# Tree walk on GpSimd during the cross attention, and the first tree's low weight parts on VectorE

## The chip, the cores and the metric

One Trainium2 chip, one of its cores. The metric is the device time of one execution in microseconds (us); lower is better. Kernel and change are compared by the median of several executions.

## The reference

A transformer block in float32 on `x` [2, 1024, 512] with a context [2, 2048, 384]:

```
x = x + cross_attention(layernorm(x), ctx)          # LN on both sides, Wq, Wk, Wv, Wo
n = layernorm(x)                                    # 2048 tokens
for each of three trees (k, v, q):                  # depth 4: 15 nodes, 16 leaves
    cur = 0
    4 times: cur = 2*cur + 1 + (n . node_w[cur] + node_b[cur] >= 0)
    leaf = cur - 15
    out = relu(n @ w1[leaf] + b1[leaf]) @ w2[leaf] + b2[leaf]      # 512 -> 64 -> 512
x = x + softmax(q k^T / sqrt(512)) v
```

Each token takes one leaf of each tree, so the kernel sorts the tokens by leaf (the router) and computes only the leaf that was taken.

## The kernel before

The engines run programs of their own, ordered by semaphores; every queue is in order. Four stages follow each other.

**Cross attention** (up to about 480 us). 16 tiles of 128 tokens, in a software pipeline written by hand: step n scores tile n, weighs tile n-1 and ends tile n-2. Of the end, TensorE does `turn_z`, `project_out`, `turn_norm` and `score_nodes` (L841: 45 node scores of a tile, 15 for each tree), VectorE `residual`, `measure_mid`, `norm_mid` (x_norm, L1489) and `nodes` (L1495, adds the node bias into `node_scores`), ScalarE `z_hi` and `norm_T` (L1152), and GpSimd `tail` (x_resb L1818, zT_lo L1820), `x_root` and `mid_root` (both L450: the root of a variance). x_norm waits for mid_root. SyncE stores both results of a tile and, behind the last scores, starts the loads of the first tree's weights: w1 beside tile 14, w2 (L642) beside tile 15.

**Router** (to about 537 us). All on VectorE after the last tile's nodes, one dependent instruction behind the other (`then` waits for each). `right` (L1606) compares all 720 scores of a partition with zero; L1613 to L1617 walk the four levels into a one-hot of the leaf for all 48 (tree, tile) pairs; L1619 to L1623 make fp16 copies and sums of two and four tiles. TensorE then counts, by products with a matrix of ones and a triangular one, the tokens ahead of each token in its leaf (L952, L954: 15 products). L1637 to L1660 turn the counts into leaf starts and each token's slot, for all trees at once; `one_hots(f)` (L1666 to L1671) and `find_slots(f)` (L963, on TensorE) invert this into the list of tokens by slot, and `table(f)` (L1677) writes it as `slot_index`. L1685 to L1691 find the leaf of each tile of slots. Beside this, ScalarE rounds the first tree's w2 to its high part (L1231: 8 casts, 64x2048 each), and the low part w2_lo = w2_raw - w2_hi is made in four pieces of four leaves, one by VectorE (L1632, put ahead of its wait for the ranks), three by GpSimd (L1883), which after that clears the slot buffers (L1888).

**The walk over the leaves** (to about 768 us). For each tree 31 tiles of 128 slots in `walk`: step m gathers tile m by GpSimd (L1917, an indirect DMA from `norm_rows` by `slot_index`), TensorE transposes it (L985), does the first layer of tile m-1 (L993) and the second of tile m-2 (L1003, L1004). ScalarE copies the leaf's w1 (L1241) and the transposed rows (L1246), VectorE makes `hidden_T` (L1713), hT (L1717, L1719) and takes the result out (L1725), and SyncE stores it (L679) from one of four buffers. Between the steps the next tree's w2 is split, two leaves in four steps (L1214, L1215 and L1747). SyncE's order at a tree's start is: wait for all three tables, load the next tree's b2 and b1 (L632, L634) and its first four leaves of w2 (L652), store tiles 0 and 1, wait for b2's two parts and place them (L658, `place_b2`), then store from tile 2 on. Steps 0 to 6 are written out, 7 to 30 are a loop of four steps a turn, and the last two are written out.

In tree 0, `one_hots(2)` is put into step 1 of VectorE, and `table(1)`, `table(2)` and the next tree's b2_lo into step 2.

**Self attention** (the rest).

Of the kernel before, what the change touches and what calls it, by code (L numbers as in the profile page):

```python
# [42 lines left out]
def build(nc, x, ctx, ln1_g, ln1_b, ln2_g, ln2_b, Wq, bq, Wk, bk, Wv, bv, Wo, bo, trees, out):  # L43
# [32 lines left out]
    with top:  # L76
# [11 lines left out]
        node_scores = sb("node_scores", [P, NT, F * NODES])  # L88
# [25 lines left out]
        node_bias = sb("node_bias", [P, F * NODES])  # L114
        c_raw = [sb(f"c_raw{i}", [P, DC]) for i in range(4)]
# [89 lines left out]
        right = sb("right", [P, FT, NODES])  # L205
        reach = [sb(f"reach{k}", [P, FT, 2 ** k]) for k in range(1, 5)]
        onehot = reach[3]
        onehot_h = sb("onehot_h", [P, F, (NT + 1) * LEAVES], F16)
        pairs = sb("pairs", [P, F, (NT + 1) * LEAVES], F16)
        fours = sb("fours", [P, F, (NT + 1) * LEAVES], F16)  # L210
        before = sb("before", [P, P], F16)
        ones_h = sb("ones_h", [P, P], F16)
# [7 lines left out]
        part_i = sb("part_i", [P, 2 * FT], I32)  # L220
        part = sb("part", [P, 2 * FT])
        iota_i = sb("iota_i", [P, P], I32)
        iota_f = sb("iota_f", [P, P])
        token_i = sb("token_i", [P, NT], I32)
        token_f = sb("token_f", [P, NT])
# [5 lines left out]
        leaf_m = sb("leaf_m", [P, F * HI_PAD])  # L231
        route_scope.close()
# [122 lines left out]
        onehots_ready = sem("onehots_ready")  # L355
# [96 lines left out]
        def walk(engine, step, n0, split_leaf=None, key_tile=None):  # L452
# [24 lines left out]

        W2_IN = 16
# [49 lines left out]
        def _(sp):  # L528
# [118 lines left out]
            cross_rows(NT - 1, False, first_w2)  # L647
# [66 lines left out]
        def _(pe):  # L714
# [1255 lines left out]
```

## Time and profile before

| | us |
|---|---|
| median of 3 executions | 989.24 (988.16 to 991.31) |
| profiled execution | 990.41, of it 988.4 in the span of the core |
| TensorE busy | 888.2 (90%) |
| VectorE, ScalarE, GpSimd busy | 579.7, 365.1, 261.0 |

The profile is of one execution; its times count from the start of the span. An engine's line gives the instruction, the operands' names and shapes, and in brackets how long the engine had been idle and what released it. Spans of an instruction hold the time in which it was held up after it had been issued.

### The profile page before, as it was taken

What the parts mean: (1) busy time and instruction counts of PE and PEld (TensorE: products, weight loads), DVE (VectorE), ACT (ScalarE), POOL (GpSimd) and SP (SyncE); (2) the same over time, 40 slices, a digit from 0 to 9 for tenths busy, and PEclk for the clock granted to TensorE, in tenths of its full rate; (3) what the DMA queues carried; (4) which work ended last, traced back from release to release, by engine and by line L of the source; (5) the groups of instructions that cost most, each with busy time, mean ns of one, the idle gap of its engine ahead of it and who ended that gap; (6) DMA issues with size and microseconds to landing.
All of it is one profiled execution on the core that took longest, in us unless ns stands there. A gap on an engine that the chain in (4) does not pass through costs nothing.

```text
span 988.4 us, 17512 instructions
## 1 busy us (share of the span) xinstructions
PE 888.2 (90%) x4901; PEld 737.8 (75%) x4902; DVE 579.7 (59%) x1234; ACT 365.1 (37%) x708; POOL 261.0 (26%) x294
## 2 busy tenths in 40 slices
PE   5889999999889999999722899999999599999998
PEld 4467999999778999998612676777777478888886
DVE  3874555555775544544388788788688334443332
ACT  2443222222342222222161577677566223322221
POOL 0440111112153111111173343444554232210000
PEclk8999999999999999999855899899999799999999
DMA  6431111111351111103501685795775333322211
GB/s 246 144 101 39 59 58 58 54 54 60 119 170 43 44 42 42 42 32 117 130 13 42 195 271 181 209 278 178 218 225 180 99 101 101 105 79 66 64 59 53
DMA packets 62891, 108.10 MB, mean 109 GB/s; under 512 B 10792, under 2 KB 27326, under 8 KB 62854
## 3 DMA queue, kind: packets, MB, share of 16 engines
q1 hardware_dynamic: 51574, 82.45, 25.6%
q0 software_dynamic: 11280, 25.20, 9.5%
q8 instruction: 18, 0.29, 0.1%
q14 instruction: 19, 0.16, 0.0%
HBM read 82.23 MB, written 36.96 MB: 121 GB/s over the span
## 4 chain that ended last, share of the span: by engine, by line
PE 79%; DVE 9%; issue 4%; DMA 3%; ACT 2%; POOL 1%; SPq 1%; ACTq 1%; DVEq 0%; POOLq 0%
PE pT L993 8%; PE pZ L422 7%; PE pZ L423 7%; PE pZ L424 7%; PE pS L422 7%; PE pS L424 7%; PE pS L423 7%; PE pS L985 4%; PE pS L1003 3%; PE pT L788 3%; PE pS L1004 2%; PE pE L841 1%; DVE c_norm L1414 1%; PE pT L1045 1%; PE pE L422 1%
## 5 line engine op out<-in xcount | busy, mean ns | idle before, releaser
L1917 POOL DMA_INDIRECT x_slot<-norm_rows,slot_index x93 | 94.3, 1014 | 119.9 <-PE pS L985 92.1
L993 PE MATMUL pT<-x_slotT,w_leaf 128*64 128x128 f32 x744 | 105.7, 287 | 2.9 <-ACT x_slotT L1246 2.9
L993 PEld LDWEIGHTS pT<-x_slotT,w_leaf 128*64 128x64 f32 x744 | 82.5, 141 | 19.3 <-issue 13.7
L422 PE MATMUL pZ<-ctx_hi,PT_hi 128*128 128x384 f32 x256 | 90.0, 351 | 0.0
L423 PE MATMUL pZ<-ctx_lo,PT_hi 128*128 128x384 f32 x256 | 86.8, 339 | 0.0
L424 PE MATMUL pZ<-ctx_hi,PT_lo 128*128 128x384 f32 x256 | 86.7, 339 | 0.0
L422 PE MATMUL pS<-ctxT_hi,q_hi 128*128 128x512 f32 x192 | 80.1, 417 | 1.3 <-DVE q_lo L1398 1.3
L424 PE MATMUL pS<-ctxT_hi,q_lo 128*128 128x512 f32 x192 | 76.1, 396 | 0.0
L423 PE MATMUL pS<-ctxT_lo,q_hi 128*128 128x512 f32 x192 | 76.0, 396 | 0.0
L1439 DVE TENSOR_TENSOR PT_lo<-pT,PT_hi 128x512 fp32r<-128x512 f32 x64 | 44.1, 691 | 50.0 <-ACT PT_hi L1138 49.9
L1138 ACT CAST PT_hi<-pT 128x512 fp32r<-128x512 f32 x64 | 37.3, 586 | 89.3 <-PE pT L788 89.3
L1725 DVE COPY y_slot<-pS 128x512 f32<-128x512 f32 x93 | 64.3, 692 | 5.5 <-PE pS L1004 2.8
L985 PE MATMUL pS<-ident,x_slot 128*128 128x128 f32 x372 | 59.5, 285 | 6.0 <-DMA x_slot<-norm_rows,slot_index 6.0
L985 PEld LDWEIGHTS pS<-ident,x_slot 128*128 128x128 f32 x372 | 47.6, 147 | 20.7 <-issue 9.5
L1241 ACT COPY w_leaf<-w 128x257 f32 x93 | 37.9, 408 | 62.3 <-DVE tile_leaf L1691 26.6
L1003 PE MATMUL pS<-w_hi,hT 128*128 x93 | 47.2, 507 | 9.3 <-DVE hT L1719 4.8
L422 PE MATMUL pS<-kT_hi,sq_hi 128*128 128x512 f32 x128 | 53.8, 420 | 1.6 <-DVE sq_lo L1759 1.6
L1246 ACT COPY x_slotT<-pS 128x512 f32<-128x512 f32 x93 | 53.9, 580 | 1.3 <-PE pS L985 1.2
L1820 POOL TENSOR_TENSOR zT_lo<-zT,zT_hi 128x384 fp32r<-128x384 f32 x16 | 16.2, 1015 | 137.2 <-ACT zT_hi L1148 137.2
L422 PE MATMUL pZ<-v_hi,sPT_hi 128*128 128x512 f32 x128 | 51.3, 401 | 1.0 <-DVE sPT_lo L1764 1.0
L424 PE MATMUL pS<-kT_hi,sq_lo 128*128 128x512 f32 x128 | 50.9, 398 | 0.0
L423 PE MATMUL pS<-kT_lo,sq_hi 128*128 128x512 f32 x128 | 50.8, 397 | 0.0
(257 smaller groups left out, 2021.0 us busy)
## 6 DMA issues: line engine op xcount, KB each, us to landing
slot_rows<-y_slot SPq DMA_DIRECT2D x93, 256.0 KB
c_raw<-in_ctx_dram SPq DMA_DIRECT2D x80, 192.0 KB, 2.7
x_raw<-in_x_dram SPq DMA_DIRECT2D x16, 256.0 KB, 2.7
x_res<-in_x_dram SPq DMA_DIRECT2D x16, 256.0 KB, 2.8
mid_rows<-x_mid SPq DMA_DIRECT2D x16, 256.0 KB, 2.0
norm_rows<-x_norm SPq DMA_DIRECT2D x16, 256.0 KB, 2.0
mid_tile<-mid_rows SPq DMA_DIRECT2D x16, 256.0 KB, 2.7
out_dram<-out_tile SPq DMA_DIRECT2D x16, 256.0 KB, 2.0
```

The source lines that it names most:

```text
L422: pe.matmul(dst, left[0], right[0], start=first, stop=False)
L423: pe.matmul(dst, left[0], right[1], start=False, stop=False)
L424: return pe.matmul(dst, left[1], right[0], start=False, stop=last)
L985: last = pe.transpose(bank(q % 2)[:, k * P:(k + 1) * P], x_slot[q][:, k * P:(k + 1) * P], ident[:, :])
L993: last = pe.matmul(pT[q][0:HID, 0:P], w1_leaf[q][:, k * HID:(k + 1) * HID], x_slotT[q][:, k * P:(k + 1) * P], start=k == 0, stop=k == KD - 1)
L1003: pe.matmul(bank(2 + q), hT[q][:, :], w2_hi[f % 2][:, ds(leaf, 1), :], start=True, stop=False)
L1138: nc.scalar.copy(PT_hi[:, j * BANK:(j + 1) * BANK], pT[j % 2][:, :]).then_inc(PT_hi_ready, 1)
L1241: nc.scalar.copy(w1_leaf[q][:, :], w1[f % 2][:, ds(leaf, 1), :]).then_inc(w1_leaf_ready, 1)
L1246: nc.scalar.copy(x_slotT[q][:, :], bank(q)).then_inc(slotT_ready, 1)
L1439: nc.vector.tensor_tensor(PT_lo[:, cols], pT[j % 2][:, :], PT_hi[:, cols].bitcast(F32), ALU.subtract).then_inc(PT_ready, 1)
L1725: v.tensor_copy(y_slot[q][:, :], bank(2 + q % 2)).then_inc(y_ready, 1)
L1917: g.indirect_dma_start(out=x_slot[q][:, :], out_offset=None, in_=norm_rows, in_offset=bass.IndirectOffsetOnAxis(ap=slot_index[:, j + f * H ...
```

## The change

- VectorE's `nodes` compares the scores in PSUM with `node_limit` (minus the bias) and writes the 45 decisions of a tile in fp16 (`right`). GpSimd walks the three trees for each tile (`follow_paths`): eight small instructions, two for each level and the last two into `onehot_h`, all but the first pair one behind the other, and a ninth that adds to a running sum over tiles (`earlier`). It is put, for tile e-1, between `tail(e)` and `mid_root(e)`; the last tile's comes alone at the end.
- GpSimd's constants for the router are made at the start of the kernel. VectorE's L1606 to L1623 are gone. TensorE ranks by two products a tree.
- The first tree's w2 is loaded ahead of w1, right behind the last scores; half of its high part is cast by ScalarE ahead of `norm_T` of the last tile. Its low part is all VectorE's: leaves 0 to 7 ahead of the wait for the ranks, 8 to 15 behind `one_hots(1)`. TensorE waits for it leaf by leaf.
- From the ranks on, VectorE works by trees: `positions(f)` and `leaves_of(f)` take the place of the instructions for all. Trees 1 and 2 come later, in steps 1 to 3 of tree 0. Two instructions of the scan go.
- Tree 0's walk is written out to its end, without a loop. The next tree's b2 parts in tree 0 move from step 2 to step 7.

```diff
-            turn(0)
-            with engine.Fori(1, TQ - 1) as i:
+            written_out = TQ - 1 if n0 == 0 else 1
+            for i in range(written_out):
                 turn(i)
+            if written_out < TQ - 1:
+                with engine.Fori(written_out, TQ - 1) as i:
...
+                sp.dma_start(w2_raw[0][0:HID], trees[0]["w2"].rearrange("l h n -> h l n")).then_inc(w2_first_in, 16)
                 for k in range(4):
                     rows_w1(0, k)
 
-            def first_w2():
-                sp.dma_start(w2_raw[0][0:HID], trees[0]["w2"].rearrange("l h n -> h l n")).then_inc(w2_first_in, 16)
+            def first_b():
                 sp.wait_ge(z_filled, NT)
                 rows_b(0)
...
             pe.wait_ge(nodes_ready, NT)
             turn_b1(0)
 
-            pe.wait_ge(route_consts, 4)
-            W = (NT + 1) * LEAVES
-            pe.wait_ge(onehots_ready, 1)
+            pe.wait_ge(route_consts, 6)
+            pe.wait_ge(paths_ready, NT)
             for f in range(F):
-
-
-                for back in range(1, NT, 4):
-                    pe.matmul(bank(f)[:, back * LEAVES:W], ones_h[:, :], fours[:, f, 0:W - back * LEAVES],
-                              start=back == 1, stop=False, skip_group_check=True)
-                last = pe.matmul(bank(f)[:, 0:W], before[:, :], onehot_h[:, f, :], start=False, stop=True,
-                                 skip_group_check=True)
-            last.then_inc(ranks_filled, 1)
+                pe.matmul(bank(f)[:, 0:(NT + 1) * LEAVES], ones_h[:, :], earlier[:, f, :], start=True, stop=False)
+                pe.matmul(bank(f)[:, 0:(NT + 1) * LEAVES], before[:, :], onehot_h[:, f, :], start=False, stop=True
+                          ).then_inc(ranks_filled, 1)
...
+                    if f == 0 and m in (1, 2):
+                        pe.wait_ge(ranks_read, m + 1)
                     if not edge or m < SLOT_TILES:
                         turn_rows(m, q)
                     if not edge or 1 <= m <= SLOT_TILES:
                         first_layer(m - 1, (q + 1) % 2)
-                    if f == 0 and edge and m in (1, 2):
-                        find_slots(m)
+                    if f == 0 and m in (2, 3):
+                        find_slots(m - 1)
+                    if f == 0 and edge and 2 <= m < 2 + LEAVES:
+                        pe.wait_ge(w2_lo_ready, m - 1)
+                    if f > 0 and edge and m == 2:
+                        pe.wait_ge(w2_lo_ready, LEAVES * (f + 1))
                     if edge and m == 2:
-                        pe.wait_ge(w2_lo_ready, LEAVES * (f + 1))
                         pe.wait_ge(b2_placed, 32 * (f + 1))
...
+            def first_w2_high(leaves):
+                act.wait_ge(w2_first_in, 16)
+                act.wait_ge(z_filled, NT)
+                for l in leaves:
+                    nc.scalar.copy(w2_hi[0][0:HID, l:l + 4, :], w2_raw[0][0:HID, l:l + 4, :]).then_inc(w2_hi_ready, 4)
+                    nc.scalar.copy(w2_hi[0][HID:P, l:l + 4, :], w2_raw[0][0:HID, l:l + 4, :]).then_inc(w2_hi_ready, 4)
+
             def norm_T(e):
+                if isinstance(e, int) and e == NT - 1:
+                    first_w2_high(range(0, 8, 4))
...
             b2_high(0)
-            act.wait_ge(w2_first_in, 16)
-            act.wait_ge(z_filled, NT)
-            for l in range(0, LEAVES, 4):
-                for half in range(2):
-                    nc.scalar.copy(w2_hi[0][half * HID:(half + 1) * HID, l:l + 4, :], w2_raw[0][0:HID, l:l + 4, :]
-                                   ).then_inc(w2_hi_ready, 4)
...
-                    if edge and m == 2 and f + 1 < F:
+                    if edge and m == (7 if f == 0 else 2) and f + 1 < F:
                         b2_high(f + 1)
-                if f == 0:
-                    act.wait_ge(tile_leaf_ready, 1)
+                act.wait_ge(tile_leaf_ready, f + 1)
...
+            def first_w2_low(l, n):
+                dve.wait_ge(w2_hi_ready, 8 * ((l + n - 1) // 4 + 1))
+                nc.vector.tensor_tensor(w2_lo[0][0:HID, l:l + n, :], w2_raw[0][0:HID, l:l + n, :],
+                                        w2_hi[0][0:HID, l:l + n, :].bitcast(F32), ALU.subtract).then_inc(w2_lo_ready, n)
...
                 dve.wait_ge(nodes_filled, e + 1)
-                nc.vector.tensor_tensor(node_scores[:, ds(e, 1), :], pE[:, 0:F * NODES], node_bias[:, :], ALU.add
-                                        ).then_inc(nodes_ready, 1)
+                at_least(dve, path_step, e * PATH_STEPS)
+                nc.vector.tensor_tensor(right[:, :, :].rearrange("p f n -> p (f n)"), pE[:, 0:F * NODES],
...
-            dve.wait_ge(nodes_ready, NT)
-            then(v.tensor_scalar(right[:, :, :].rearrange("p (f t) n -> p t f n", f=F),
-                                 node_scores[:, :, :].rearrange("p t (f n) -> p t f n", f=F), 0.0, None, ALU.is_ge))
...
             dve.wait_ge(b1_turned, 1)
             v.tensor_copy(w1[0][:, :, KD * HID], pE[:, 0:LEAVES]).then_inc(b1_placed, 1)
-
-            dve.wait_ge(w2_hi_ready, 2 * 4)
-            v.tensor_tensor(w2_lo[0][0:HID, 0:4, :], w2_raw[0][0:HID, 0:4, :], w2_hi[0][0:HID, 0:4, :].bitcast(F32),
-                            ALU.subtract).then_inc(w2_lo_ready, 4)
-
-            dve.wait_ge(ranks_filled, 1)
+            then(v.tensor_scalar(tile_row[:, :], iota_f[:, 0:HI_PAD], float(P), None, ALU.mult))
+
+
+            first_w2_low(0, 4)
+            first_w2_low(4, 4)
+
...
+                v.tensor_tensor(place[:, f * NT:(f + 1) * NT, :], bank(f)[:, 0:NT * L].rearrange("p (t l) -> p t l", t=NT),
+                                base[:, f:f + 1, :].broadcast_to([P, NT, L]), ALU.add).then_inc(ranks_read, 1)
+
+            def positions(f):
+                own = slice(f * NT, (f + 1) * NT)
+                dve.wait_ge(ranks_read, f + 1)
+                then(v.tensor_tensor(place[:, own, :], place[:, own, :],
+                                     onehot_h[:, f, 0:NT * L].rearrange("p (t l) -> p t l", t=NT), ALU.mult))
+                then(v.tensor_reduce(pos[:, own], place[:, own, :], AX.X, ALU.add))
+                then(v.tensor_copy(token_slot[:, own], pos[:, own]))
+                v.tensor_single_scalar(part_i[:, 0, own], token_slot[:, own], P.bit_length() - 1, ALU.arith_shift_right)
+                then(v.tensor_single_scalar(part_i[:, 1, own], token_slot[:, own], P - 1, ALU.bitwise_and))
+                then(v.tensor_copy(part[:, :, own], part_i[:, :, own]))
...
+            def leaves_of(f):
+                own = slice(f * HI_PAD, (f + 1) * HI_PAD)
+                wide = [P, HI_PAD, L]
+                then(v.tensor_tensor(leaf_cmp[:, own, :], tile_row[:, :].rearrange("p (n a) -> p n a", a=1).broadcast_to(wide),
+                                     ends[:, f:f + 1, :].broadcast_to(wide), ALU.is_ge))
+                then(v.tensor_reduce(leaf_f[:, own], leaf_cmp[:, own, :], AX.X, ALU.add))
+                then(v.tensor_scalar(leaf_m[:, own], leaf_f[:, own], float(LEAVES - 1), None, ALU.min))
+                v.tensor_copy(tile_leaf[:, own], leaf_m[:, own]).then_inc(tile_leaf_ready, 1)
+            positions(0)
             one_hots(0)
+            leaves_of(0)
             table(0)
-            for f in range(F):
-                wide = [P, HI_PAD, LEAVES]
-                last = v.tensor_tensor(leaf_cmp[:, f * HI_PAD:(f + 1) * HI_PAD, :],
-                                       iota_f[:, 0:HI_PAD].rearrange("p (n a) -> p n a", a=1).broadcast_to(wide),
-                                       ends[:, f:f + 1, :].broadcast_to(wide), ALU.is_ge)
-            then(last)
-            then(v.tensor_reduce(leaf_f[:, :], leaf_cmp[:, :, :], AX.X, ALU.add))
-            then(v.tensor_scalar(leaf_m[:, :], leaf_f[:, :], float(LEAVES - 1), None, ALU.min))
-            v.tensor_copy(tile_leaf[:, :], leaf_m[:, :]).then_inc(tile_leaf_ready, 1)
+            positions(1)
             one_hots(1)
+            first_w2_low(8, 4)
+            first_w2_low(12, 4)
...
-                    if f == 0 and edge and m == 1:
+                    if f == 0 and m == 1:
+                        positions(2)
                         one_hots(2)
-                    if f == 0 and edge and m == 2:
+                    if f == 0 and m == 2:
                         table(1)
+                        leaves_of(1)
+                    if f == 0 and m == 3:
                         table(2)
+                        leaves_of(2)
                     if not edge or 2 <= m:
                         result(m - 2, (q + 2) % 4)
-                    if edge and m == 2 and f + 1 < F:
+                    if edge and m == (7 if f == 0 else 2) and f + 1 < F:
                         dve.wait_ge(b2_hi_ready, f + 2)
...
+            def follow_paths(e):
+                wait_apart(pool, nodes_ready, e + 1)
+                for k in range(4):
+                    if k < 3:
+                        wide = reach[k][:, :, :].rearrange("p f (n side) -> p f n side", side=2)
+                    else:
+                        wide = onehot_h[:, :, ds(e * LEAVES, LEAVES)].rearrange("p f (n side) -> p f n side", side=2)
+                    own = right[:, :, 2 ** k - 1:2 ** (k + 1) - 1]
+                    if k == 0:
+                        g.tensor_copy(wide[:, :, :, 1], own).then_inc(path_step, 1)
+                        g.tensor_scalar(wide[:, :, :, 0], own, -1.0, 1.0, ALU.mult, ALU.add).then_inc(path_step, 1)
+                        wait_apart(pool, path_step, e * PATH_STEPS + 2)
+                    else:
+                        g.tensor_tensor(wide[:, :, :, 1], reach[k - 1][:, :, :], own, ALU.mult).then_inc(path_step, 1)
+                        wait_apart(pool, path_step, e * PATH_STEPS + (2 * k + 1))
+                        g.tensor_tensor(wide[:, :, :, 0], reach[k - 1][:, :, :], wide[:, :, :, 1], ALU.subtract
+                                        ).then_inc(path_step, 1)
+                        wait_apart(pool, path_step, e * PATH_STEPS + (2 * k + 2))
+                g.tensor_tensor(earlier[:, :, ds(e * LEAVES + LEAVES, LEAVES)], earlier[:, :, ds(e * LEAVES, LEAVES)],
+                                onehot_h[:, :, ds(e * LEAVES, LEAVES)], ALU.add).then_inc(paths_ready, 1)
+                wait_apart(pool, paths_ready, e + 1)
...
             with pool.Fori(TQ - 1, NT - 3) as e:
                 tail(e)
                 x_root(e + 3)
+                follow_paths(e - 1)
                 mid_root(e)
             for e in range(NT - 3, NT):
                 tail(e)
+                follow_paths(e - 1)
                 mid_root(e)
-            pool.wait_ge(nodes_ready, NT)
+            follow_paths(NT - 1)
             pool.wait_ge(norm_stored, 16 * NT)
...
-            for l in range(4, LEAVES, 4):
-                pool.wait_ge(w2_hi_ready, 2 * (l + 4))
-                g.tensor_tensor(w2_lo[0][0:HID, l:l + 4, :], w2_raw[0][0:HID, l:l + 4, :],
-                                w2_hi[0][0:HID, l:l + 4, :].bitcast(F32), ALU.subtract).then_inc(w2_lo_ready, 4)
```

## Rows read from the trace of the kernel before

**Rows 1.** Busy time by stage: us, PE, PEld, DVE, ACT, POOL, granted clock, DMA share, GB/s.

```profile
300.00:480.00 180.00, 178.80 (x1020) 162.93 (x1019) 88.90 (x171) 46.18 (x72) 25.60 (x30) 1.00 0.16 53
...
497.60:537.30 39.70, 3.31 (x32) 2.48 (x33) 37.76 (x52) 13.37 (x8) 21.96 (x19) 0.50 0.04 8
```

**Rows 2.** Timeline of the router's first half: start us, duration us, instruction.

```profile
497.41 0.20 DVE L1495 TENSOR_TENSOR node_scores<-pE,node_bias 128x45 f32<-128x45 f32 x1 [3.82 <-PE pE L841]
499.29 1.26 POOL L1877 TENSOR_TENSOR b_lo<-b_raw,b_hi 16x512 fp32r<-16x512 f32 x1
499.38 1.39 DVE L1616 TENSOR_TENSOR reach<-reach,right 128x192 f32<-128x192 f32 x1
500.81 0.36 DVE L1617 TENSOR_TENSOR reach<-reach 128x192 f32<-128x192 f32 x1
503.62 14.00 POOL L1883 TENSOR_TENSOR w_lo<-w_raw,w_hi 64x2048 fp32r<-64x2048 f32 x3 [2.57 <-ACT w_hi L1231]
...
510.98 0.41 PE L954 MATMUL pS<-onehot_h,before 128*128 128x272 f16 x1
513.18 6.33 DVE L1627 CAST token_f<-token_i 128x16 f32<-128x16 int32 x1
517.57 1.91 POOL L1888 MEMSET x_slot<- 128x512 f32 x4
519.64 2.27 DVE L1632 TENSOR_TENSOR w_lo<-w_raw,w_hi 64x2048 fp32r<-64x2048 f32 x1
521.84 0.19 DVE L1637 TENSOR_SCALAR n_leaf<-pS 128x48 int32<-128x48 f32 x1
```

**Rows 3.** Timeline from the slot positions to the first table and gather.

```profile
525.31 0.96 DVE L1655 TENSOR_TENSOR place<-place,reach 128x768 f32<-128x768 f32 x1
528.08 0.69 DVE L1666 TENSOR_TENSOR hi_hot<-iota_f,part 128x512 f32<-128x512 f32 x1
531.85 0.59 PE L963 MATMUL pT<-hi_tok,lo_hot 128*128 128x32 f16 x16 [20.45 <-DVE lo_hot L1671]
532.58 1.89 DVE L1685 TENSOR_TENSOR leaf_cmp<-iota_f,scan 128x512 f32<-128x512 f32 x3
```

**Rows 4.** Timeline of tree 0's first tiles: a gather beside lo_hot, VectorE's hidden_T, SyncE.

```profile
538.05 2.28 DVE L1671 TENSOR_TENSOR lo_hot<-iota_f,part 128x2048 f16<-128x2048 f32 x1
539.31 1.89 POOL L1917 DMA_INDIRECT x_slot<-norm_rows,slot_index  x1 [0.30 <-issue]
...
549.00 0.70 SPq L652 DMA_DIRECT2D w_raw<-in_L_ffn_v_w_dram  x1
...
554.84 0.34 DVE L1713 TENSOR_SCALAR hidden_T<-pT,w_leaf 64x128 f32<-64x128 f32 x1 [1.19 <-PE pT L993]
555.42 0.61 ACT L1214 CAST w_hi<-w_raw 64x512 fp32r<-64x512 f32 x1
```

**Rows 5.** All of L1713 in tree 0: ns min/median/max, first and last start; the chain.

```profile
L1713 DVE TENSOR_SCALAR hidden_T<-pT,w_leaf x31: 333/338/344, 541.8 to 615.3; 64x128 f32<-64x128 f32 x31
...
560.15 1.02 PE pT L993 x8
...
562.27 1.02 PE pT L993 x8
```

**Rows 6.** Timeline: a step of the cross attention, then an index copy and its gather.

```profile
356.75 0.55 POOL L450 TENSOR_TENSOR mid_rstd<-mid_var,minus_half 128x1 f32<-128x1 f32 x1 [4.83 <-DVE mid_var L445]
359.14 0.75 DVE L1489 TENSOR_SCALAR x_norm<-x_mid,mid_moments,mid_rstd 128x512 f32<-128x512 f32 x1
361.15 0.60 PE L835 MATMUL pE<-ident,x_norm 128*128 128x128 f32 x4
...
792.55 0.98 POOL L1894 DMA_INDIRECT k_rows<-slot_rows,kv_index  x1 [0.82 <-POOL kv_index L1892]
```

**Rows 7.** Timeline of the last tile's end: idle time of ScalarE, then the w2_hi casts.

```profile
494.80 0.59 ACT L1152 COPY x_normT<-pE 128x512 f32<-128x512 f32 x1 [9.80 <-PE pE L835]
495.80 15.35 ACT L1231 CAST w_hi<-w_raw 64x2048 fp32r<-64x2048 f32 x8
```

More of the change, by code:

```diff
@@ L87, in build @@
         ident = sb("ident", [P, P])
-        node_scores = sb("node_scores", [P, NT, F * NODES])
+        onehot_h = sb("onehot_h", [P, F, (NT + 1) * LEAVES], F16)
+        earlier = sb("earlier", [P, F, (NT + 1) * LEAVES], F16)
+        before = sb("before", [P, P], F16)
+        ones_h = sb("ones_h", [P, P], F16)
+        iota_i = sb("iota_i", [P, P], I32)
+        iota_f = sb("iota_f", [P, P])
+        token_i = sb("token_i", [P, NT], I32)
+        token_f = sb("token_f", [P, NT])
         slot_index = sb("slot_index", [P, F * HI_PAD], I32)
@@ L114, in build @@
         node_bias = sb("node_bias", [P, F * NODES])
+        node_limit = sb("node_limit", [P, F * NODES])
+        right = sb("right", [P, F, NODES], F16)
+        reach = [sb(f"reach{k}", [P, F, 2 ** k], F16) for k in range(1, 4)]
         c_raw = [sb(f"c_raw{i}", [P, DC]) for i in range(4)]
@@ L204, in build @@
         FT = F * NT
[L205 to L212, printed above, removed]
         n_leaf = sb("n_leaf", [P, F * LEAVES], I32)
-        n_tiles_i = sb("n_tiles_i", [P, F * LEAVES], I32)
+        n_rows_i = sb("n_rows_i", [P, F * LEAVES], I32)
         scan = [sb(f"scan{i}", [P, F, LEAVES]) for i in range(5)]
-        n_tiles = sb("n_tiles", [P, F, LEAVES])
         base = sb("base", [P, F, LEAVES])
@@ L219, in build @@
         pos = sb("pos", [P, FT])
[L220 to L225, printed above, removed]
+        part_i = sb("part_i", [P, 2, FT], I32)
+        part = sb("part", [P, 2, FT])
         lo_hot = sb("lo_hot", [P, FT, P], F16)
@@ L475, in walk @@
                     key_tile(TQ - 1)
+        PATH_STEPS = 8
         W2_IN = 16
@@ L1658, in _ @@
-            v.tensor_single_scalar(part_i[:, 0:FT], token_slot[:, :], P.bit_length() - 1, ALU.arith_shift_right)
-            then(v.tensor_single_scalar(part_i[:, FT:2 * FT], token_slot[:, :], P - 1, ALU.bitwise_and))
-            then(v.tensor_copy(part[:, :], part_i[:, :]))
+                v.tensor_copy(scan[k + 1][:, :, 0:d], scan[k][:, :, 0:d])
+                then(v.tensor_tensor(scan[k + 1][:, :, d:], scan[k][:, :, d:], scan[k][:, :, 0:LEAVES - d], ALU.add))
+            ends = scan[4]
@@ new lines, in _ @@
+            then(v.tensor_tensor(base[:, :, :], ends[:, :, :], scan[0][:, :, :], ALU.subtract))
+            for f in range(F):
+                v.tensor_tensor(place[:, f * NT:(f + 1) * NT, :], bank(f)[:, 0:NT * L].rearrange("p (t l) -> p t l", t=NT),
[10 more added lines that the diff above has]
+                then(v.tensor_copy(part[:, :, own], part_i[:, :, own]))
@@ L1842, in _ @@
             x_root(2)
-            with pool.Fori(0, TQ - 2) as e:
+            g.memset(ones_h[:, :], 1.0).then_inc(route_consts, 1)
+            g.memset(before[:, :], 1.0).then_inc(route_consts, 1)
+            g.memset(onehot_h[:, :, NT * LEAVES:], 0.0).then_inc(route_consts, 1)
+            g.memset(earlier[:, :, 0:LEAVES], 0.0)
+            pool.wait_ge(route_consts, 3)
+            g.affine_select(out=before[:, :], in_=before[:, :], compare_op=ALU.is_gt, fill=0.0, base=0,
+                            pattern=[[1, P]], channel_multiplier=-1).then_inc(route_consts, 1)
+            g.iota(iota_i[:, :], pattern=[[1, P]], base=0, channel_multiplier=0).then_inc(route_consts, 1)
+            g.iota(token_i[:, :], pattern=[[-P, NT]], base=NT * P, channel_multiplier=-1).then_inc(route_consts, 1)
+            pool.wait_ge(route_consts, 6)
+            tail(0)
+            x_root(3)
+            mid_root(0)
+            with pool.Fori(1, TQ - 2) as e:
                 tail(e)
                 x_root(e + 3)
+                follow_paths(e - 1)
                 mid_root(e)
```

65 lines of the change are left out of this document (20 added, 45 removed).

## The prediction

> **What bounds the kernel now.** I read the stages by busy time and clock first. In the cross attention TensorE is busy 178.80 of 180 us: there, work that GpSimd or VectorE takes on is free as long as nobody waits for it. The router is the opposite: 39.70 us from the last nodes to the first gathered rows, TensorE busy 3.31 of them, VectorE 37.76 [rows 1]. So the router's length is VectorE's own chain, and what the change takes out of it comes off the end.
>
> Then the router's timeline, for what holds that chain up. Little of it is computing. TensorE has the ranks at about 511.4, yet VectorE takes them up at 521.84: it sits in token_f, a cast of 16 elements that shows 6.33 us, and then in a 2.27 us piece of w2_lo. token_f ends at 519.5, when GpSimd's four clears end (517.57 + 1.91), and those follow its three w2_lo pieces of 4.67 us each [rows 2]. The reader is to see that a small VectorE instruction stands for as long as GpSimd's runs.
>
> **The change, part by part.** I name S the time at which VectorE takes up the ranks (n_leaf), 521.84 before. Up to the last nodes (497.6) I expect no change.
>
> *The tree walk in the cross attention.* Per tile nine GpSimd instructions. GpSimd is idle for 4.83 us between x_root and mid_root of a step, and x_norm takes the root only at 359.14, 2.4 us after mid_rstd began, because a reduction stands before it; x_norm ends at 359.9 and TensorE turns it at 361.15 [rows 6]. The pass may thus take 4.8 us without any delay, 4.8 + 1.8 = 6.6 before x_norm is late, and 7.8 before TensorE is. The trace has no small product on GpSimd. The nearest are a clear of 512 elements, 0.48 (1.91 / 4) [rows 2], and a root of one element, 0.55 [rows 6]; a product of 24 should be below both, and the wait for the one before comes on top. A dependent pair in a loop shows 0.82 us of gap behind a copy, of which a gather's own issue gap of 0.30 is part [rows 4, 6], so a register wait is worth up to 0.5. I take 0.6 us a step in the loops (5.4 a pass, hidden) and 0.4 written out (3.5); the bounds are 0.3 and 1.0 (9 a pass). The passes beside the last three tiles, written out, have the same cover: hidden. The last pass alone lies on the path.
>
> *S after.* The pass starts at 497.7; alone it would end at 501.2, and six rank products instead of 15 take 1.6, so ranks at 502.9. VectorE meanwhile does four small instructions (to about 499.0) and two pieces of w2_lo, 2.27 each [rows 2], to 503.6. So S is 503.7 if the two engines do not disturb each other. Do they? A product of 192 elements on VectorE shows 1.39 us beside GpSimd's b2_lo (499.29 to 500.55), the like one just after it 0.36 [rows 2]; a gather on GpSimd shows 1.89 beside VectorE's lo_hot, with two operands in SBUF, instead of about 1.0 [rows 4, 6]. Both directions are thus there. The w2_lo pieces have the same kind of operands. I take it that each holds GpSimd's next step for its whole length: three or four steps are done by 499.0, one gets in between the pieces, and the last four or five come after 503.6, to 505.5; six products: **S = 507.3**, 14.5 earlier than before.
>
> The Trainium skill (SBUF — State Buffer, "SBUF: two separate sides") calls the port pair that VectorE and GpSimd share an exclusive lock, held for a whole instruction, the loser fully blocked. It names VectorE's instructions with two SBUF inputs against a GpSimd one that reads SBUF: by it S is near 507, and without it near 503.7. No row here shows a VectorE product holding a GpSimd product, so this speaks against the change's placement further than the rows do.
>
> *From S to the steady walk.* One instruction less in the scan: 525.31 - 521.84 = 3.5 becomes 3.2. Positions go from 2.77 (525.31 to 528.08) to about 1.55 for one tree: product and reduction fall from 0.96 to 0.36 each, the six small ones stay. one_hots and the product behind it stay at 3.8 [rows 3]. leaves_of(0), a third of the wide comparison (0.65), a reduction of as many elements (0.6) and two small, 1.8, covers the 0.59 us of find_slots but ends about 1 us after it. Table at S + 10.6 (before: 10.7). Then positions(1), one_hots(1) 5.3 and two pieces of w2_lo 4.5 before VectorE can make hidden_T of tile 0: S + 20.4. Step 1 holds hidden 0.9 and positions(2), one_hots(2) 5.3; step 2 hidden 0.9, table and leaves 2.0, result 0.7; step 3 the same 3.6. hidden_T of tile 3 at S + 33.8, against 554.84 - 521.84 = 33.0 before [rows 2, 4]. Besides, GpSimd's b2_lo and clears (1.3 + 0.5 + 1.9) now fall between 505.5 and 509, beside the scan's small instructions; token_f shows that these wait out back-to-back clears [rows 2]: +1.3 (0 to 1.9). So tile 3 at 507.3 + 35.1 = 542.4: **12.4 us earlier**.
>
> *ScalarE.* Four casts of 1.92 (15.35 / 8) go into 9.80 us of idle time before norm_T: 7.7, hidden, if w2 has landed by 485; it is now asked for at 461 instead of 479. The other four end at 503.6 as VectorE needs them only at S + 16. Without that cover the casts would push norm_T, at worst 7.7 us [rows 7].
>
> *What is late next.* SyncE waits for all tables, now at S + 31 + 1.3 = 539.6, then b2 and b1 (three issues, about 0.4 each by the 0.70 of the w2 issue [rows 4], an estimate) and the first w2 of tree 1. Before, it was issued at 549.00 and ScalarE used it at 555.42 without a wait [rows 4]: it needs at most 6.4; I estimate 5 from the traffic. Now 541 + 5.5, against ScalarE's wish at about 543: ScalarE stands 3 us with x_slotT of tile 5 queued behind, and TensorE behind that. Its double buffers and its slow clock (0.5 up to here) [rows 1] hide some: **+2.5** (0 to 4).
>
> b2_lo comes in step 7 instead of 2, and `place_b2` stands in SyncE's queue ahead of the stores from tile 2 on. Four result buffers: VectorE's result of tile 6 in step 8 waits for store 2, which is issued only behind b2_lo and two placing DMAs (1.3 as for b2 and b1 by my estimate) and lands some 2.5 us later, 4 us behind b2_lo; the slot would be wanted 1.5 to 2 us behind it. TensorE waits for hidden_T behind the result: **+2** (0 to 3).
>
> *Written-out walk.* Tiles 3 to 30 take 615.3 - 554.84 = 60.5 us for 27, 2.24 each [rows 4, 5]; its even stretches run at 2.12, the chain there being TensorE's own [rows 5]. Register work gone can give 0 to 3 us: **-1**.
>
> Sum against the profiled 990.41: -14.5 + 0.8 + 1.3 + 2.5 + 2 - 1 = -8.9, so 981.5. The profiled execution is 1.2 over the median; on the median 989.24 - 8.9, **980**.
>
> **The rivals.**
> 1. *Nothing is given back.* The pieces don't hold GpSimd (S = 503.7), and the w2 wait and the store wait hide: -8.9 - 3.6 - 4.5 = -17, 972; with only one of the two, 974 to 977. For: short GpSimd steps may slip in, and the clock is low anyway. Against: rows of both directions.
> 2. *More is given back.* TensorE's clock stays at the router's 0.5 [rows 1] longer, since VectorE now feeds it a tile each 4 to 6 us for three steps. At half the clock a tile of 2.12 us takes 4.2: two tiles more at it cost 4, and the waits come at their upper ends: gain 3 to 5, 985.
> 3. *Slower.* The pass of the tree walk in the loops is longer than its cover. Place: mid_root, queued behind it, then x_norm, then turn_norm. From 7.8 us a pass (0.87 a step) each us more costs TensorE a us in some 11 tiles; with the 9 us gained, it decides at 8.6 us a pass, 0.96 a step. At 1.0 a step (9.0 a pass) the loops lose 13 us and the kernel is at 993. For it: a copy and its dependent gather are 1.0 apart [rows 6]. Against: a part of that is the gather's issue.
> 4. *The waits were never the path*, no change: hardly, since TensorE stands idle 36 us.
>
> **How the numbers follow.** Forecast case 0.48 (976.5 to 983.5), rival 1 0.25, rival 2 0.14, rival 3 0.09, no change 0.04. A difference under 0.3% (3 us) can't be told from none here: 986.3 to 992.2. Faster: 0.48 + 0.25 + 0.12 + 0.02 = 0.87; same 0.06; slower 0.07. The range takes in most of rivals 1 and 2: 971 to 986.
>
> **What the profile would show.** GpSimd's pass between x_root and mid_root, 5 to 6 us in the loop, with x_norm where it was, and the cross attention's end still at 497.6. In the last pass, one GpSimd step that lasts over 2 us beside a w2_lo piece (if all are under 0.5, rival 1). n_leaf near 507, slot_index near 519, hidden_T of tile 3 near 542. A ScalarE wait for tree 1's w2 around step 4, and one of VectorE for the store of tile 2 in step 8; tile 30's hidden_T near 606. Nodes of the last tile after 500 would mean rival 3, the clock at 0.5 beyond 548 rival 2.

## The result, and the profile after

The changed kernel takes 981.12 us (median of 20 runs, 978.24 to 985.34), the kernel before, run beside it, 988.05 (20 runs, 982.07 to 992.81). The ratio of the means is 0.9942, interval 0.9923 to 0.9961: faster by 0.58%, some 5.7 us (the two medians differ by 6.9). 980 (971 to 986) had been forecast. The profiled execution takes 984.18 us with a span of 982.5, against 990.41 and 988.4 before: 5.9 less in the span. Both profiled executions are slower than the median of their kernel, by 3.1 and 2.4 us, so the account below is one of two single executions.

**The tree walk in the cross attention** is where it was expected. Timeline of GpSimd in the step that [rows 6] show of before:

```profile
353.83 0.55 POOL L451 TENSOR_TENSOR x_rstd<-x_var,minus_half 128x1 f32<-128x1 f32 x1
354.33 0.19 POOL L1841 COPY reach<-right 128x3 f16<-128x3 f16 x1
...
357.54 0.28 POOL L1850 TENSOR_TENSOR earlier<-earlier,onehot_h  x1 [0.28 <-POOL onehot_h L1847]
359.25 0.55 POOL L451 TENSOR_TENSOR mid_rstd<-mid_var,minus_half 128x1 f32<-128x1 f32 x1 [1.43 <-DVE mid_var L446]
```

Nine steps fill 3.5 us (354.33 to 357.82) of what were 4.83 idle ones, and 1.43 are left: the pass is hidden. A step is 0.19 to 0.28 us long and 0.39 to 0.5 behind the one before.

**The router.** Stage windows (columns as in [rows 1]), the second row from the last nodes to the first tile's rows; then the timeline:

```profile
300.00:480.00 180.00, 178.69 (x1010) 162.17 (x1011) 89.51 (x172) 45.73 (x71) 41.04 (x103) 0.99 0.20 56
500.10:528.10 28.00, 5.66 (x37) 4.02 (x38) 24.12 (x47) 7.96 (x8) 15.76 (x20) 0.50 0.10 28
```

```profile
500.09 0.21 DVE L1508 TENSOR_TENSOR right<-pE,node_limit 128x45 f16<-128x45 f32 x1 [3.82 <-PE pE L846]
500.35 0.17 DVE L1624 CAST token_f<-token_i 128x16 f32<-128x16 int32 x1
501.10 0.20 POOL L1847 TENSOR_TENSOR reach<-reach 128x6 f16<-128x6 f16 x1
501.14 4.51 DVE L1484 TENSOR_TENSOR w_lo<-w_raw,w_hi 64x2048 fp32r<-64x2048 f32 x2
501.38 2.13 POOL L1845 TENSOR_TENSOR reach<-reach,right 128x12 f16<-128x12 f16 x1
503.59 2.13 POOL L1847 TENSOR_TENSOR reach<-reach 128x12 f16<-128x12 f16 x1
506.43 0.27 POOL L1850 TENSOR_TENSOR earlier<-earlier,onehot_h 128x48 f16<-128x48 f16 x1
508.41 0.21 DVE L1635 TENSOR_SCALAR n_leaf<-pS 128x48 int32<-128x48 f32 x1 [2.76 <-PE pS L954]
508.60 2.02 POOL L1919 MEMSET x_slot<- 128x512 f32 x4
508.65 0.52 DVE L1636 TENSOR_SCALAR n_rows_i<-n_leaf 128x48 int32<-128x48 int32 x1
```

token_f is back to 0.17 us from 6.33 [rows 2], and the ranks are taken up 8.32 us behind the last nodes instead of 24.43. VectorE's pieces hold GpSimd: two of its products, one beside each piece of w2_lo, stand 2.13 us; the same product of 12 takes 0.22 where VectorE is quiet. Then GpSimd's clears run beside the scan's small instructions, of which four take about 0.5 us instead of 0.19. Each of the four ends 0.02 to 0.04 us behind one of the four clears (n_rows_i at 509.17, the first clear at 509.13).

**Tree 0** gives a good part back. The chain of waits there (start, duration, what):

```profile
541.35 4.99 DMA w_raw<-in_L_ffn_v_w_dram
...
548.59 1.97 PE pT L992 x8
...
555.91 0.68 DVE b_lo L1749
556.61 0.54 SPq L663
...
558.21 2.74 DMA slot_rows<-y_slot
...
565.15 1.97 PE pT L992 x8
```

and from the timeline, the engines that stood:

```profile
546.37 0.62 ACT L1227 CAST w_hi<-w_raw 64x512 fp32r<-64x512 f32 x1 [3.44 <-DMA w_raw<-in_L_ffn_v_w_dram]
...
548.59 0.69 PE L992 MATMUL pT<-x_slotT,w_leaf 128*64 128x128 f32 x2 [4.11 <-ACT x_slotT L1254]
...
557.48 1.09 PE L992 MATMUL pT<-x_slotT,w_leaf 128*64 128x128 f32 x8
561.04 0.69 DVE L1727 COPY y_slot<-pS 128x512 f32<-128x512 f32 x1 [3.62 <-DMA slot_rows<-y_slot]
563.30 0.49 PE L1002 MATMUL pS<-w_hi,hT 128*128 x1 [2.61 <-DVE hT L1721]
567.03 0.69 DVE L1727 COPY y_slot<-pS 128x512 f32<-128x512 f32 x1 [2.33 <-DMA slot_rows<-y_slot]
```

Both forecast waits are there, in the forecast places: ScalarE for tree 1's w2, with x_slotT and TensorE behind it, and VectorE for a result buffer whose store stands behind b2's placing (SPq L663). w2 lands at 546.34, but ScalarE then has two casts and the copies of w1 and of the rows to do before TensorE gets x_slotT. What the forecast did not have is in TensorE's windows (PE busy, granted clock, DMA share, GB/s):

```profile
542.00:546.00 4.00, 1.79 (x12) 1.00 0.80 215
546.00:550.00 4.00, 1.41 (x7) 0.65 0.46 169
550.00:554.00 4.00, 4.00 (x16) 0.50 0.00 0
554.00:558.00 4.00, 4.00 (x28) 0.99 0.26 73
558.00:562.00 4.00, 2.69 (x20) 1.00 0.73 190
562.00:566.00 4.00, 2.07 (x10) 0.79 1.02 329
566.00:570.00 4.00, 4.00 (x17) 0.50 1.05 351
```

After each stall TensorE's granted clock stands at 0.50 (1.2 GHz) for some 4 us of full work. A tile's first layer (L992, eight matmuls) takes 1.97 us there and 1.09 at 1.00 (2.4 GHz).

**The account of the profiled pair**, in us behind the last nodes, from the starts of the same instructions in both traces. "Tile k" is hidden_T of tree 0's tile k:

| | nodes at | n_leaf | slot_index | tile 0 | tile 3 | tile 12 | tile 30 | tree 1 | last tile | span |
|---|---|---|---|---|---|---|---|---|---|---|
| before | 497.41 | 24.43 | 35.06 | 44.40 | 57.43 | 77.60 | 117.93 | 124.02 | 268.74 | 988.4 |
| after | 500.09 | 8.32 | 19.34 | 29.04 | 42.18 | 73.45 | 112.83 | 118.04 | 260.45 | 982.5 |

At tile 3 the changed kernel is 15.25 us ahead, at tile 12 only 4.15. From there on it gains a little: 0.95 to tile 30, 0.9 to tree 1, 2.3 in trees 1 and 2, 0.3 behind them. The last nodes are 2.7 later.

### The profile page after: what moved, and what is told of

Read it like the earlier page. It is cut to its first block, busy times and chain, and to the rows that moved or that the text cites. A ratio compares the mean times of both kernels' runs of the same rounds, so it can differ in the third digit from the quotient of the medians.

```text
span 982.5 us, 17623 instructions
## 1 busy us (share of the span) xinstructions
PE 889.3 (91%) x4892; PEld 738.6 (75%) x4893; DVE 567.5 (58%) x1242; ACT 364.5 (37%) x708; POOL 285.8 (29%) x436
## 4 chain that ended last, share of the span: by engine, by line
PE 74%; DVE 9%; DMA 6%; issue 5%; ACT 2%; POOL 1%; SPq 1%; ACTq 1%; DVEq 0%; POOLq 0%
PE pS L423 7%; PE pS L425 7%; PE pS L424 7%; PE pZ L423 7%; PE pZ L425 7%; PE pZ L424 7%; PE pT L992 7%; PE pS L1002 3%; PE pT L793 3%; PE pS L984 3%; PE pS L1003 1%; PE pE L846 1%; PE pT L1049 1%; DMA c_raw<-in_ctx_dram 1%; PE pE L423 1%
## 5 line engine op out<-in xcount | busy, mean ns | idle before, releaser
L1948 POOL DMA_INDIRECT x_slot<-norm_rows,slot_index x93 | 99.2, 1067 | 117.9 <-PE pS L984 94.2
L992 PE MATMUL pT<-x_slotT,w_leaf 128*64 128x128 f32 x744 | 108.1, 292 | 7.5 <-ACT x_slotT L1254 7.4
L992 PEld LDWEIGHTS pT<-x_slotT,w_leaf 128*64 128x64 f32 x744 | 84.6, 144 | 24.4 <-issue 12.5
```

The lines of the kernel that those rows point to most:

```text
L992: last = pe.matmul(pT[q][0:HID, 0:P], w1_leaf[q][:, k * HID:(k + 1) * HID], x_slotT[q][:, k * P:(k + 1) * P], start=k == 0, stop=k == KD - 1)
L1948: g.indirect_dma_start(out=x_slot[q][:, :], out_offset=None, in_=norm_rows, in_offset=bass.IndirectOffsetOnAxis(ap=slot_index[:, j + f * H ...
```

## The experiments

The first four ran beside 13 runs of the kernel before (median 988.11), the others beside 23 (986.55); each ratio is to the kernel before of its own group. The account of each, as above, each from one profiled execution:

| | median, runs | ratio (interval) | nodes at | n_leaf | tile 3 | tile 12 | tile 30 | last tile |
|---|---|---|---|---|---|---|---|---|
| the change | 981.12, 20 | 0.9942 (0.9923 to 0.9961) | 500.09 | 8.32 | 42.18 | 73.45 | 112.83 | 260.45 |
| b2_step4 | 975.99, 6 | 0.9876 (0.9830 to 0.9922) | 498.49 | 8.32 | 42.18 | 67.82 | 107.29 | 253.70 |
| early_w2 | 975.82, 6 | 0.9875 (0.9836 to 0.9914) | 499.26 | 8.31 | 42.25 | 67.49 | 106.92 | 252.95 |
| both | 973.99, 6 | 0.9868 (0.9828 to 0.9907) | 497.56 | 8.33 | 42.29 | 62.53 | 101.03 | 250.16 |
| b2_step4_loop | 978.60, 8 | 0.9901 (0.9867 to 0.9936) | 496.79 | 8.32 | 42.28 | 67.90 | 106.94 | 257.05 |
| before_again | 986.87, 1 | none | 494.29 | 24.42 | 57.01 | 78.03 | 118.29 | 268.88 |
| paths_first | 980.61, 12 | 0.9940 (0.9918 to 0.9962) | 498.69 | 8.40 | 41.28 | 70.54 | 109.17 | 254.54 |
| both_paths | 969.67, 6 | 0.9825 (0.9790 to 0.9860) | 493.38 | 8.39 | 41.35 | 63.01 | 102.50 | 251.49 |
| walk_on_dve | 979.85, 12 | 0.9933 (0.9911 to 0.9956) | 497.99 | 9.82 | 47.35 | 67.87 | 108.28 | 259.43 |

**b2_step4**: b2's low part in step 4 instead of 7, on both engines, so that it is placed before a result buffer is wanted again.

```
-                    if edge and m == (7 if f == 0 else 2) and f + 1 < F:
+                    if edge and m == (4 if f == 0 else 2) and f + 1 < F:
```

> The changed kernel with one edit: in tree 0 ScalarE's and VectorE's parts of the next tree's b2 come in step 4 instead of step 7. In the changed kernel VectorE waits 3.6 and 2.3 us for stores in steps 8 and 10 and the first layer runs at half clock afterwards. Theory (the placing of b2, queued on SyncE ahead of the stores from tile 2 on, holds those stores): both waits go, the first layer behind them takes 1.02 instead of 1.97 us, and hidden_T of tile 12 comes about 6 us earlier after the last nodes; the wait of ScalarE for the next tree's w2 (3.4 us) stays. Time: 5 to 6 us under the changed kernel, about 975. Rival (the stores are slow by themselves, because w2 and the gathers fill the DMA engines): the waits stay, no change over 1 us.

Timeline, the copies of a result that waited before:

```profile
542.22 0.67 DVE L1749 TENSOR_TENSOR b_lo<-b_raw,b_hi 16x512 fp32r<-16x512 f32 x1
542.92 0.54 SPq L663 DMA_DIRECT2D w_lo<-b_hi  x1
...
545.11 0.62 ACT L1227 CAST w_hi<-w_raw 64x512 fp32r<-64x512 f32 x1 [3.25 <-DMA w_raw<-in_L_ffn_v_w_dram]
...
555.99 0.69 DVE L1727 COPY y_slot<-pS 128x512 f32<-128x512 f32 x1
```

No copy waits for a store any more, the w2 wait stays at 3.25, and tile 12 comes 5.63 us earlier. In this pair of profiles the store wait cost 5.6 us, not 2.

**early_w2**: the router's scratch is laid out so that tree 1's w2_raw is not under it. SyncE can then load b2, b1 and the first w2 of tree 1 without waiting for the router's tables.

```
+        below_hots = sb("below_hots", [P, LEAVES * W1 + LEAVES * D - small_words])
+        lo_hot = sb("lo_hot", [P, FT, P], F16)
+        leaf_cmp = sb("leaf_cmp", [P, F * HI_PAD, LEAVES])
...
-                sp.wait_ge(tables_ready, F)
                 sp.wait_ge(b2_placed, 32 * f)
-                sp.wait_ge(w2_lo_ready, LEAVES * f)
+                if f >= 2:
+                    sp.wait_ge(w2_lo_ready, LEAVES * f)
```

> The changed kernel with one edit: the router's scratch is laid out so that it leaves the next tree's w2_raw free, and SyncE asks for tree 1's b2, b1 and first four leaves of w2 as soon as tree 0's b2 is placed, not behind all three tables. Theory (ScalarE waits for the landing of w2, and TensorE behind x_slotT of tile 5, 4.1 us): that wait is gone, the clock does not fall, tile 4's hidden_T comes 2 to 3 us behind tile 3's instead of 6.0; 4 to 6 us faster than the changed kernel. The two store waits stay. Rival (VectorE's load in steps 1 to 4 sets the pace anyway): under 1.5 us.

The first w2 of tree 1 is issued at 512.59 instead of 541.35, ScalarE doesn't wait for it, and tile 12 comes 5.96 us earlier; the store wait is still there. In this pair the w2 wait cost 6.0 us, not 2.5.

**both**: the two edits together.

> Both edits together: early w2 and b2 in step 4. If the two waits add up: 9 to 11 us faster than the changed kernel, about 971, tiles 3 to 30 of tree 0 in about 61 us as in the kernel before (the changed one: 70.6). If they hide each other (one wait moves into the other), not more than the larger of the two alone.

TensorE's windows of this kernel (PE busy, granted clock, DMA share, GB/s):

```profile
542.00:546.00 4.00, 2.95 (x22) 1.00 0.53 148
546.00:550.00 4.00, 3.92 (x27) 1.00 0.92 275
550.00:554.00 4.00, 3.77 (x26) 1.00 0.96 315
554.00:558.00 4.00, 4.00 (x28) 1.00 0.72 206
...
562.00:566.00 4.00, 4.00 (x29) 1.00 0.97 258
```

The clock stays at 1.00, and tile 12 comes 10.92 us earlier than in the change, near the sum of the two (11.6). From tile 3 to 12 it takes 20.24 us against the 20.17 of the kernel before: these two waits and the clock behind them are the whole give-back.

The time falls short of the expectation, which was about 971 and 9 to 11 us under the change: it is 7.1 under it by the medians, and its ratio is only 0.001 under that of either edit alone, within the intervals. The profile shows where some of it went. From tree 1's first tile to the last this kernel takes 143.7 us, against 141.2 and 140.8 with one edit; the next run takes that up.

**b2_step4_loop**: b2_step4 with tree 0's walk as a loop again, `written_out = 1`.

> b2 in step 4, and tree 0's walk with its loop again (steps 7 to 30 not written out), against b2_step4. Theory (writing out gives 0 to 3 us, 1 forecast): 0 to 2 us slower than b2_step4, tiles 12 to 30 at 2.24 us each instead of 2.19. Rival (straight code costs instruction fetches, which also load the DMA engines): faster than b2_step4.

From tile 12 to 30 it takes 39.04 us, the written-out one 39.47: tree 0's own tiles gain nothing by being written out. Yet its profile is 2.8 us longer in trees 1 and 2 (144.0 from tree 1's first tile to the last, against 141.2). That holds over all profiles: with tree 0 as a loop (this kernel, before, before_again, walk_on_dve) 144.0 to 145.1, written out 140.2 to 143.7. The medians differ by as much (978.60 and 975.99), but their intervals overlap.

The traces show what those later trees differ in. TensorE's mean granted clock over this stretch, beside its length:

| | us | clock |
|---|---|---|
| paths_first | 140.2 | 1.00 |
| early_w2 | 140.8 | 1.00 |
| b2_step4 | 141.2 | 0.99 |
| the change | 142.4 | 0.98 |
| both_paths | 143.0 | 0.97 |
| both | 143.7 | 0.98 |
| b2_step4_loop | 144.0 | 0.96 |
| before_again | 144.5 | 0.97 |
| before | 144.7 | 0.97 |
| walk_on_dve | 145.1 | 0.97 |

At the start of each of these trees TensorE stands once or twice for 0.8 to 1.5 us in all ten traces, and the clock falls behind some of these stalls and not behind others. Its low stretches lie only there. So the later trees are longer where the clock fell. Whether the loop makes it fall, or these single executions happened to come out so, isn't settled, and with it whether writing out gains 0 or 3 us.

**before_again**: the kernel before, unchanged, once more.

> The kernel before once more, for one more profile. The changed kernel's last nodes stood at 500.09 us, the kernel before's at 497.41; 2.5 us of it arose between the nodes of tiles 6 and 7, where both reload the context. Theory: that is the scatter of single executions and not the change; here the last nodes fall anywhere from 496.5 to 500.5, with steps of 25.1 us in both kernels. Rival (the walk on GpSimd delays the reload): here 497.4 within 0.3.

The last nodes come at 494.29, outside what either theory had said. Over all profiles they lie between 493.4 and 500.1, both ends from kernels with the same cross attention. The 2.7 us by which the change's profile is late there are within that scatter, and the rival (a longer cross attention) isn't shown.

It can be narrowed. From the nodes of tile 7 to those of tile 14, the steady stretch, all three profiles of the old cross attention take 164.5 us and all seven of the new 164.3: the walk costs nothing there. The scatter lies before the first nodes (121.8 to 125.6), between tiles 6 and 7, where the context is loaded anew (41.2 to 42.2 old, 41.2 to 44.0 new), and in the last step (14.9 in all three old ones, 13.8 to 16.2 new). The means of the last nodes are 496.6 (old) and 497.8 (new); a cost of 1 us at those places can't be excluded.

**paths_first**: VectorE takes up its first two pieces of w2_lo only after GpSimd's last pass.

```
+            dve.wait_ge(paths_ready, NT)
             first_w2_low(0, 4)
```

> The changed kernel with one wait more: VectorE holds its first two pieces of w2_lo until GpSimd's last tree walk is done. In the changed kernel two steps of that walk last 2.13 us each, beside the pieces. Theory (a product with two operands in SBUF on VectorE holds up GpSimd's product for its whole length): all nine steps of the last walk last 0.2 to 0.3 us, the ranks are there about 3.8 us earlier, but the pieces now end last: n_leaf at +7.8 to +8.0 us behind the last nodes instead of +8.3, and the time stays within 1 us. Rival (the 2.13 us steps have another cause, such as the strides of fp16 operands): they stay at 2.13.

```profile
499.98 0.22 POOL L1846 TENSOR_TENSOR reach<-reach,right 128x12 f16<-128x12 f16 x1
...
501.20 0.27 POOL L1851 TENSOR_TENSOR earlier<-earlier,onehot_h 128x48 f16<-128x48 f16 x1
501.55 1.26 POOL L1912 TENSOR_TENSOR b_lo<-b_raw,b_hi 16x512 fp32r<-16x512 f32 x1
501.68 5.48 DVE L1484 TENSOR_TENSOR w_lo<-w_raw,w_hi 64x2048 fp32r<-64x2048 f32 x2 [2.02 <-POOL earlier L1851]
...
503.38 1.92 POOL L1920 MEMSET x_slot<- 128x512 f32 x4
507.09 0.19 DVE L1636 TENSOR_SCALAR n_leaf<-pS 128x48 int32<-128x48 f32 x1
507.31 0.19 DVE L1637 TENSOR_SCALAR n_rows_i<-n_leaf 128x48 int32<-128x48 int32 x1
```

With VectorE away no step of the pass is longer than 0.27 us, which shows that the pieces had held the two long ones, and the pass ends at +2.8 us. But n_leaf comes no earlier (8.40 to 8.32): the pieces have only moved behind the pass, and the first of them now stands 1.0 us beside GpSimd's b_lo. What is gained is that the clears fall beside the pieces, which they don't lengthen, instead of the scan: tile 3 is 0.9 earlier. The median is that of the change. Both waits are still there (3.96 us on ScalarE, 3.57 and 1.93 for stores), but the clock was low for less time behind them: tiles 3 to 12 take 29.26 us, where the change took 31.27.

**both_paths**: both and paths_first.

> Early w2, b2 in step 4, and the two pieces held until the last walk is done. If what paths_first brings adds to the rest: up to 0.5 us under the kernel with both edits (973.99), so no difference that can be told.

969.67 us, 1.75% (1.4 to 2.1) faster than the kernel before, and the lowest median of the study. No difference from `both` that could be told had been expected; its median is 4.3 us lower, and all six runs lie below all six of `both`, though the intervals of the two ratios overlap. The profile doesn't say that the added wait did it: its last nodes come 4.2 us earlier than those of `both`, in the scatter above, and from there to the end of the span it takes 474.1 us against 472.9. So what paths_first adds here isn't shown.

The profile also bears on the clock. Around tiles 2 to 4 TensorE stands three times in both kernels, 1.26, 1.26 and 1.04 us in `both`, 1.26, 1.26 and 1.05 here, but here the clock fell (PE busy, granted clock, DMA share, GB/s):

```profile
534.00:538.00 4.00, 1.73 (x12) 1.00 0.44 136
538.00:542.00 4.00, 3.95 (x17) 0.58 0.62 180
```

Tiles 3 to 12 take 21.66 us, 1.4 more than in `both`. Against paths_first, the same kernel with both waits in it, this is 7.6 us less; against the change, `both` had 11.0 less. So the two waits together cost 8 to 11 us, by how long the clock stayed low behind them.

**walk_on_dve**: the kernel before, with one edit: GpSimd's three pieces of w2_lo go to VectorE, behind `one_hots(1)`.

```
             one_hots(1)
+            for l in range(4, LEAVES, 4):
+                dve.wait_ge(w2_hi_ready, 2 * (l + 4))
+                v.tensor_tensor(w2_lo[0][0:HID, l:l + 4, :], ...
...
-            for l in range(4, LEAVES, 4):
-                pool.wait_ge(w2_hi_ready, 2 * (l + 4))
-                g.tensor_tensor(w2_lo[0][0:HID, l:l + 4, :], ...
```

> The kernel before with one edit: GpSimd's three pieces of w2_lo go to VectorE, behind one_hots(1). The tree walk stays on VectorE after the last nodes, for all 48 tiles at once, with its 15 rank products. Theory (what held VectorE was GpSimd's pieces, not the walk): fours, iota_f and token_f fall from 4.39, 4.52 and 6.33 us to 0.2 to 0.3 each, n_leaf at +10 to +11.5 us behind the last nodes (before +24.4, changed kernel +8.3), so the pieces are worth some 13.5 of the 16.1 us and the walk on GpSimd only 2 to 3. hidden_T of tile 0 is late by the three pieces on VectorE (at about +35.5; before +44.4), and nothing is given back in the walk: about 979 to 981, like the changed kernel. Rival (the tree walk carries the gain): n_leaf at +18 or later.

Timeline of the router, to be read beside [rows 2], and of the pieces' new place:

```profile
501.38 0.36 DVE L1617 TENSOR_TENSOR reach<-reach 128x192 f32<-128x192 f32 x1
505.25 0.17 DVE L1627 CAST token_f<-token_i 128x16 f32<-128x16 int32 x1
505.54 2.27 DVE L1632 TENSOR_TENSOR w_lo<-w_raw,w_hi 64x2048 fp32r<-64x2048 f32 x1
507.81 0.21 DVE L1637 TENSOR_SCALAR n_leaf<-pS 128x48 int32<-128x48 f32 x1
...
526.25 6.68 DVE L1695 TENSOR_TENSOR w_lo<-w_raw,w_hi 64x2048 fp32r<-64x2048 f32 x3
...
532.86 0.34 DVE L1717 TENSOR_SCALAR hidden_T<-pT,w_leaf 64x128 f32<-64x128 f32 x1
```

The whole tree walk of 16 tiles still stands in VectorE's chain here, and n_leaf comes 9.82 us behind the nodes: 14.6 of the 16.1 us gained at that point come from three pieces that GpSimd no longer runs, 1.5 from all the rest (the walk on GpSimd and six rank products, with one piece more on VectorE). The pieces cost it back before the first tile (tile 3 at 47.35), but then nothing is late: tiles 3 to 12 take 20.5. By the median (979.85 against 981.12) it equals the change, with the whole tree walk still in the router.

## Why the prediction held, and where it didn't

**S, the ranks taken up: right, 1.6 us too late.** Forecast 9.9 us behind the last nodes, measured 8.32, so the term -14.5 is -16.1. The mechanism is the forecast one, in both directions: VectorE had stood behind GpSimd's pieces (walk_on_dve), and its own pieces hold GpSimd's steps (paths_first). Four steps ran before the first piece, one stood beside each piece and three came behind; the forecast had one between the pieces and four or five behind. By the rule of the Trainium skill (SBUF — State Buffer, "SBUF: two separate sides"), S would be near 507, 9.6 behind the nodes; the trace agrees on who is held, with 2.13 against 0.22 us. The size was off since a step has a pitch of 0.29 us written out, not 0.4, and the pieces began earlier (1.05 us behind the nodes, not 1.6): the three steps behind them took 0.9 us (505.80 to 506.70), where four or five at 0.4 had been put at 1.9. Rival 1's reason, that the pieces don't hold GpSimd, is false. Keeping the pieces back until the pass is done gains nothing either (paths_first): both stand before n_leaf in any order.

**From S to tile 3: right in the mechanism, 1.2 us too much.** +0.8 and the clears' +1.3 were forecast, +0.86 in all was measured (33.86 against 33.00). The clears did lengthen the scan: 11.02 us from n_leaf to slot_index, 10.03 in paths_first, where they are past. So +1.0 is theirs; the +0.8 forecast for the rest measures nothing.

**The cross attention, ScalarE's casts: right.** Both hidden; the pass has 1.43 us to spare in the loop. Rival 3 is false: it needed 0.87 us a step, a step takes 0.39 to 0.5. The prediction's own sign for it, last nodes after 500, did come (500.09), but that place scatters by more between kernels with the same cross attention.

**The w2 wait and the store wait: right in place, wrong in size. This is the step that failed.** +2.5 (0 to 4) and +2 (0 to 3) had been forecast. The experiments give 6.0 and 5.6 against the change's profile, and 11.1 are missing between tiles 3 and 12 of it (8 by the pair with paths_first). The bounds looked only at how long something is late. ScalarE's wait was nearly as forecast (3.44 against 3), but TensorE stood 4.11 us: its buffers hid nothing, and ScalarE did its casts and copies first. Then 4 us of full work at clock 0.50 come on top, which is 2 us more of work at 1.00: 4.11 + 2 = 6.1. The store wait made TensorE idle 2.61 us, again with the clock down behind it, and with the next stores just behind (2.33 us of a second wait). Rival 2 had this mechanism but at another place, as a clock that stays low from the router. Its sign, 0.5 beyond 548, came too, but the clock stood at 1.00 from 542 to 546 and was lost afresh.

**The written-out walk: not shown.** -1 was forecast from register work saved in tree 0. The profile has -0.95 between tiles 12 and 30. The profiles of before, before_again and walk_on_dve show 40.3 to 40.4 us there and the six written-out ones 38.5 to 39.5, but b2_step4_loop 39.0 too. So about 1 us is gained, and not by writing out; what gains it isn't shown.

The sum was -8.9 and the profile says -5.9, the runs -5.7 by the ratio. The end point fits for partly wrong reasons: gains of 1.6 (S), 1.2 (to tile 3) and 3.5 (tree 1 and behind, part of it the clock) were not forecast, and neither were 6.6 us of the two waits, nor the 2.7 us of scatter in this execution's cross attention. That these cancel to 3 us is luck.

What the change is named for is the smaller part of it. Taking GpSimd's three pieces off the router alone (walk_on_dve) brings the same time; the tree walk on GpSimd is free, but the 1.5 us at n_leaf that are left for it can't be seen in the time.

## What to carry to other kernels

When a stage ends earlier, list what was timed by its old end: loads that wait for its scratch, and small jobs that stand in a store queue ahead of the stores. Here two such waits took 8 to 11 of 16 us, and another place for one small product and for the router's scratch gave them back. Price a stall of TensorE not by its own length alone but with the slower clock behind it, in the rows of the same trace. And a long two-operand product that holds up another engine belongs where that engine has nothing on the path.

## What the runs showed of the hardware

- A GpSimd product of 12 elements takes 0.22 us and 2.13 beside a VectorE product of 64x2048 with two operands in SBUF. The same holds the other way: VectorE's piece stood 1.0 us beside GpSimd's b_lo.
- GpSimd's clears (0.53 us each) hold VectorE's small instructions too: four of them, 0.17 to 0.19 us alone, took 0.44 to 0.52 and each ended 0.02 to 0.04 us behind a clear. They leave a wide product of two operands alone (5.48 us for two pieces in paths_first, 1.0 of it beside b_lo). Behind GpSimd's pieces the same clears had held one cast until the last of them had ended [rows 2]; why it wasn't let in between two of them was not tried.
- A stall of 4.1 us in TensorE's stream, and one of 2.6, were each followed by the lower clock. After shorter ones the granted clock came out either way: behind stalls of 1.26, 1.26 and 1.04 us it stayed at 1.00 in `both`, behind 1.26, 1.26 and 1.05 us it fell in `both_paths`, and behind the stalls of 0.8 to 1.5 us at the start of trees 1 and 2 it fell in some executions and not in others.
- One execution of an unchanged stage ends up to 7 us from another (nodes at 493.4 to 500.1), and the stretch behind the stalls varies by 1 to 2 us with the clock. An experiment of this size is read from times inside the stage, and from more than one profile.
